# Graph network, sorting stage: the three counting matmuls of a group write three column groups of one bank, and one operation scans a batch

## The edit

The counts of the three parts c = 0, 1, 2 are written to partitions 32c to 32c + 8 of one bank, in place of partitions 0 to 8 of three banks. The bank is set to zero once. One scan covers partitions 0 to 72 (CNT = 73), with the rows between the parts unused. The capped sums are then written by three operations each, one for a part, back to the places where they were.

```diff
-            restart = sb("restart", [BG, IB, TG], F32, early)
+            restart = sb("restart", [P, IB, TG], F32, early)
...
-            x_run = sb("x_run", [BG, VB * IB, TG], F32, early)
+            x_run = sb("x_run", [P, IB, TG], F32, early)
...
-        cnt_ps = psum[0:BG, VB:2 * VB, 0:IB * TG]
+        CNT = 32 * (VB - 1) + BG
+        cnt_ps = psum[:, VB + 1, 0:IB * TG]
...
+            step(V.memset(cnt_ps, 0.0))
...
                 v.wait_ge(counted, b + 1)
-                for c in range(VB):
-                    V.tensor_tensor_scan(x_run[:, c * IB:(c + 1) * IB, :].rearrange("p i t -> p (i t)"),
-                                         restart[:, :, :].rearrange("p i t -> p (i t)"),
-                                         cnt_ps[:, c, :], 0.0, ALU.mult, ALU.add).then_inc(scanned, 1)
+                V.tensor_tensor_scan(x_run[0:CNT, :, :].rearrange("p i t -> p (i t)"),
+                                     restart[0:CNT, :, :].rearrange("p i t -> p (i t)"),
+                                     cnt_ps[0:CNT, :], 0.0, ALU.mult, ALU.add).then_inc(scanned, 1)
...
-                v.wait_ge(scanned, (VB + 1) * (b + 1))
-                V.tensor_scalar(over[0:BG, :], x_run[:, :, TG - 1], -float(C), 0.0, ALU.add, ALU.max).then_inc(over_set, 1)
-                V.tensor_scalar(xy[0:BG, b % 2, :, :], x_run[:, :, :], float(CS + P), -float(P), ALU.min, ALU.add).then_inc(x_set, 1)
+                v.wait_ge(scanned, 2 * (b + 1))
+                for c in range(VB):
+                    V.tensor_scalar(over[0:BG, c * IB:(c + 1) * IB], x_run[32 * c:32 * c + BG, :, TG - 1], -float(C), 0.0,
+                                    ALU.add, ALU.max).then_inc(over_set, 1)
+                for c in range(VB):
+                    V.tensor_scalar(xy[0:BG, b % 2, c * IB:(c + 1) * IB, :], x_run[32 * c:32 * c + BG, :, :], float(CS + P),
+                                    -float(P), ALU.min, ALU.add).then_inc(x_set, 1)
...
                 if k == 0 and b:
-                    pe.wait_ge(scanned, (VB + 1) * b)
+                    pe.wait_ge(scanned, 2 * b)
                 for c in range(VB):
-                    last = mm(cnt_ps[:, c, :], onecol[:, k, :],
+                    last = mm(cnt_ps[32 * c:32 * c + BG, :], onecol[:, k, :],
                               oh[:, q % (LEAD + 1), c * IB:(c + 1) * IB, :].rearrange("p i t -> p (i t)"),
                               start=k == 0, stop=k == BG - 1)
...
-                pe.wait_ge(over_set, b + 1)
+                pe.wait_ge(over_set, VB * (b + 1))
...
-                pe.wait_ge(x_set, b + 1)
+                pe.wait_ge(x_set, VB * (b + 1))
```

## The program it belongs to

```python
# x: (6250, 64); src, dst: (106250,) edges with self loops, sorted by dst
h = x @ W_in + b_in
for each of 4 layers:
    m = silu(concat(h[src], h[dst]) @ eW1 + eb1)
    m = silu(m @ eW2 + eb2)
    agg = segment_sum(m, src, num_segments=6250)
    z = silu(concat(h, agg) @ nW1 + nb1) @ nW2 + nb2
    h = h + z
return layernorm(x + h @ W_out + b_out)
```

## The kernel as it stood

| what | before |
|---|---|
| time, median of 3 | 4742.83 us (4742.35 to 4744.67) |
| profiled execution: time, span | 4743.13 us, 4741.2 us |
| TensorE busy between 200 and 700 us, by windows of 100 us | 94.9 to 95.6 us of each 100 |
| VectorE busy in the same windows | 63.4 to 66.8 us of each 100 |
| granted TensorE clock in them | 0.53 to 0.59 |
| granted TensorE clock at 1000 to 1200 us, in the layers | 1.00 |
| TensorE idle in all, 140 to 770 us | 33.8 us |
| scan of 9 x 510 (L638), 18 of them | 1178 ns median |
| `xy` of 9 x 1530 (L647), `over` of 9 x 51 (L646), 6 each | 939 ns, 198 ns median |
| one group, start of one count to the next, at 401.05 us | 11.48 us |
| VectorE's work behind one rank, 405.19 us to the end of `picks` | 7.26 us |
| count of batch 0 (27 matmuls), start and busy time | 130.84 us, 7.74 us |
| first three scans, start and busy time | 139.35 us, 3.41 us |
| first `overflow` starts, first `rank` starts | 143.22 us, 146.20 us |

### One profiled run, no edit

The page is one execution under the profiler, slowest core; times in us unless marked ns, Lnnn a source line. Parts: engine busy times, 40 slices in busy tenths (PEclk is TensorE's granted clock), DMA queues, the critical chain, the costliest instruction groups (busy, mean ns, idle before and its releaser), DMA issues.

```text
span 4741.2 us, 152666 instructions
## 1 busy us (share of the span) xinstructions
PE 4125.9 (87%) x61334; PEld 3444.7 (73%) x61934; DVE 3611.0 (76%) x6183; ACT 1882.5 (40%) x3570; POOL 385.8 (8%) x517
## 2 busy tenths in 40 slices
PE   4899995189999994999999948999999489999994
PEld 4577774178888872788888727888887278888872
DVE  3666667389999982899999827999998289999983
ACT  1000000155555542555555424555554245555540
POOL 1000000110000001100000011000000110000000
PEclk8555555599999996999999969999999699999996
DMA  2000000244555531445555314455554145555531
GB/s 57 0 0 0 0 0 8 50 145 152 152 154 152 151 109 44 147 152 152 153 153 151 106 43 143 152 152 152 152 153 111 43 145 154 151 153 152 152 99 27
DMA packets 408932, 512.61 MB, mean 108 GB/s; under 512 B 141932, under 2 KB 199309, under 8 KB 408717
## 3 DMA queue, kind: packets, MB, share of 16 engines
q1 hardware_dynamic: 396917, 501.52, 35.7%
q0 software_dynamic: 7040, 7.10, 1.1%
q10 hardware_dynamic: 4860, 2.48, 0.2%
HBM read 493.12 MB, written 17.82 MB: 108 GB/s over the span
## 4 chain that ended last, share of the span: by engine, by line
PE 81%; issue 11%; DVE 3%; POOL 1%; DMA 1%; ACTq 1%; ACT 0%; POOLq 0%; DVEq 0%; SPq 0%
PE psum L1045 81%; ACTq L926 1%; POOL tab_a L512 1%; POOL tab_b L517 1%; DMA aggT<-in_x_dram 0%; DVE oh L631 0%; DMA spill_g<-dst_table,spill_at 0%; DMA gath<-dst_table,g_idx 0%; DVE a_i L655 0%; DMA records<-rec,pos_i 0%; DVE recv L705 0%; DVE osd L660 0%; POOL gath L496 0%; ACT xT L945 0%; DVE spill_d L698 0%
## 5 line engine op out<-in xcount | busy, mean ns | idle before, releaser
L1045 PE MATMUL psum<-w_sb,s 128*128 128x128 f32 x7208 | 969.5, 275 | 32.8 <-ACT s L1027 1.1
L1010 ACT ACTIVATE msg<-psum 128x512 f32<-128x512 f32 (+1 forms) x1000 | 554.3, 554 | 1079.7 <-PE psum L1045 1079.7
L1045 PE MATMUL psum<-pick,rows 125*64 125x512 bf16 (+1 forms) x6000 | 780.1, 368 | 218.2 <-ACT rows L991 218.2
L1045 PEld LDWEIGHTS psum<-w_sb,s 128*128 128x128 f32 x7208 | 949.1, 192 | 22.1 <-ACT s L1027 1.6
L1045 PEld LDWEIGHTS psum<-pick,tab_b 128*64 128x64 bf16 x36000 | 840.7, 113 | 164.8 <-issue 1.5
L1045 PE MATMUL psum<-pick,tab_b 128*64 128x80 bf16 (+5 forms) x36000 | 859.1, 199 | 0.0
L1045 PE MATMUL psum<-msg,pick_t 128*128 128x192 bf16 x7200 | 816.4, 254 | 12.0 <-DVE msg L848 12.0
L843 DVE TENSOR_TENSOR msg_r<-msg 128x512 f32<-128x512 f32 (+1 forms) x1000 | 636.2, 636 | 202.8 <-ACT msg L1014 191.0
L818 DVE TENSOR_SCALAR pick<-ids_bc,part 128x2048 bf16<-128x2048 bf16 (+1 forms) x1000 | 700.1, 700 | 51.7 <-DMA ids_bc<-dst_rows_d 41.9
L1000 ACT ACTIVATE s<-psum 128x512 f32<-128x512 f32 (+1 forms) x1000 | 556.6, 557 | 323.0 <-PE psum L1045 322.5
L1045 PEld LDWEIGHTS psum<-msg,pick_t 128*128 128x128 bf16 x7200 | 636.9, 147 | 51.2 <-issue 13.3
(11 more groups left out here) (226 smaller groups left out, 2564.9 us busy)
## 6 DMA issues: line engine op xcount, KB each, us to landing
ids_bc<-src_rows_d SPq DMA_DIRECT2D x800, 256.0 KB, 3.1
ids_bc<-dst_rows_d SPq DMA_DIRECT2D x800, 256.0 KB, 3.6
ids_bc<-src_rows_d SPq DMA_DIRECT2D x200, 128.0 KB, 2.7
ids_bc<-dst_rows_d SPq DMA_DIRECT2D x200, 128.0 KB, 3.1
msg<-dst_table SPq DMA_DIRECT2D x216, 32.0 KB, 1.7
src_table<-pick SPq DMA_DIRECT2D x40, 156.2 KB
dst_table<-pick SPq DMA_DIRECT2D x40, 156.2 KB
spill_g<-dst_table,spill_at POOLq DMA_INDIRECT x200, 3.1
```

The lines of the kernel that those rows point to most:

```text
L1010: A.activation(msg[:, s, 0:tiles, :].rearrange("p t e -> p (t e)"), z_ps[:, s, 0:tiles * EH], ACT.Silu).then_inc(msg_set, 1)
L1045: return nc.tensor.matmul(o, a, b, start=start, stop=stop)
```

## Timing with the edit

Faster: a run takes 0.7% less time than it did.

| | before | after |
|---|---|---|
| time, median of 5 | 4744.67 us (4742.35 to 4745.77) | 4709.45 us (4694.50 to 4717.02) |
| ratio, 95% interval | | 0.993 (0.9911 to 0.995) |
| profiled execution, span | 4741.2 us | 4698.3 us |

The kernel became 35.2 us faster by the medians. Its times scatter over 22.5 us. To see where the time went, the span is cut at two instructions that both kernels have: the start of `flag_m` on VectorE, just ahead of the first one-hot tile, and the start of the last `place` matmul. The second row of each kernel is another execution, profiled later.

The account below looks back on a forecast made before the run. The prediction took TensorE, busy about 95 of every 100 us, to bound the sort. Counts saving 37 to 40 us and scans 1 us net made 38 to 41 us less: 4703 us, range 4694 to 4718 us.

Parts of the forecast that it names:

- Point 1: TensorE's counts in the sort: three matmuls run together, one step of 0.43 to 0.5 us per count, 37 to 40 us saved.
- Point 2: Ranks in the sort: the granted clock could lose its short stretches above half, costing 5 to 9 us.
- Point 3: Scans at batch ends: only the first shows; 2.4 us saved, split operations about 0.5 and clearing about 0.6 us back.
- The small loss that was expected at the five later batch ends: After the five waits in the sort, where rank ends about when picks is ready: a small loss, likely, no size given.
- Point 4: Whole kernel: 38 to 41 us less in sum, 4703 us predicted; faster by over 0.2% had chance 0.92.
- The strongest way to the other side: Sort: three groups not together, clock at half throughout, split and clearing operations add up; about 4755 us, no separate chance.

## Review

### Why the prediction was right in its direction and its main term, and short by one term

**The main cause** of the measured gain is that three counting matmuls, sent to three column groups of the array, run at the same time. TensorE bounds the sort, and a count held it for 0.52 us in place of 1.37 us. With that part of the change alone, three scans and single operations as before and nothing cleared, the sort from `flag_m` to the last place took 618.0 us; with the whole change 617.6 and 617.7 us; before 647.3 and 647.8 us.

**Point 1: a count shrinks from 1.37 to between 0.43 and 0.5 us, read off the layers, where six matmuls in two column halves took 0.84 us in place of some 1.26.** Right in the mechanism, with 0.02 us more than the upper end: 0.52 us. The reading of the layers compared unlike things, the length of six matmuls with its tail (0.84 us) and six steps without one (six times 0.22 us is 1.32). From the start of those six to that of the next matmul it is 0.68 us (1103.72 to 1104.40), about half of 1.32, so the layers bear out the step even better than was said. 42 counts lie between the first and the last place; the steps from count to rank fell there from 57.6 to 22.2 us in sum, by 35.4 us. One more count lies just ahead of the first place. That is 36 us in place of the 37 to 40 of the forecast. The Trainium skill, on the page "TensorE: Matmul & The Clock Gate", section "Measured speedup vs the span model", gives 2.38 times for three column tiles; this case's traces show 1.37 / 0.52 = 2.6 times, and 1.25 / 0.52 = 2.4 times against serial counts of 73 columns.

**Point 2: the clock could lose its short full-speed stretches and cost 5 to 9 us on the ranks.** This was named but left out of the sum, and that was the step that failed. It happened in each of the three traces with concurrent counts: the granted clock between the first and the last place was 0.50, against 0.55 in both traces of before. The rank matmuls went from 195.5 to 203.3 us of busy time, 7.8 us; in the second pair of traces it was 7.5 us. The busy time holds tails that overlap what follows. By the time from the first matmul of a rank to the start of place, summed from the first place to the last, the ranks went from 128.1 to 133.5 us in the first pair and from 128.9 to 133.6 us in the second: 5.4 and 4.7 us lost. The steps into the counts grew by 0.9 us, about half of it the longer wait at the batch ends. So 35.4 - 5.4 - 0.9 = 29.1 and 35.4 - 4.7 - 0.9 = 29.8 us are left, and the stretch from the first to the last place shrank by 29.1 and 29.9 us. The first rank, ahead of the first place, lost 0.9 and 1.4 us more. In all the clock cost about 6 us, inside the 5 to 9 us that had been named for it. With the counts made serial again, on tiles of 73 columns, and everything else of the change kept, the clock was 0.57 and the ranks took 191.7 us; with narrow serial counts, before the change, it was 0.55. So it is the concurrent counting that takes the fast stretches away. Why the chip grants them in one case and not in the other isn't settled: the busy share of TensorE is the same 96%, and no run here separates what decides it.

**Point 3: the single scan is hidden but for the first batch, 1 us more in sum.** Right in kind, a little smaller in size. The waits for the one-hot tile at five batch ends stayed at 25 us. From `flag_m` to the first rank matmul the traces show 19.9 and 20.0 us before, 19.3 and 19.2 us after: 0.6 to 0.8 us gained. The clearing of the bank (0.48 us) and the split operations pay back most of the two scans. From `flag_m` to the first place only 0.2 to 0.6 us of gain are left (30.3 and 29.9 us before, 29.7 twice after), though a concurrent count saves 0.84 us there too, since the first rank lost its 0.9 to 1.4 us to the clock. The small loss that was expected at the five later batch ends, with no price, was 0.6 us of wait for the one-hot tile (24.8 to 25.4 us). It isn't there with the column groups alone (24.8 us) and is there with serial counts and the single scan (25.4 us), so it comes with the scan and the split operations and not with the shorter counts.

**Point 4: 4703 us.** The sum of 38 to 41 us should have been 30, which is about 4713 us from 4743. The median of the first five runs was 4709.45 us, and of five later ones 4713.90 us; before, it was 4744.67 and, in the later runs, 4739.48 us. These differences of 35 and 26 us lie around the 30 us that the sort shows in both pairs of traces. The rest is no work of the change, and so it was partly chance that the first median came within 7 us of the forecast: the stretch ahead of the sort took 117.6 or 126.2 us with it and 118.1 or 126.3 us without it, depending on whether the clock rose near 100 us (0.83 with the change and 0.80 without, from 100 to 110 us) or not (0.50 in the other trace of each), and the layers behind the sort varied from 3963.1 to 3969.2 us in all traces. The range of 4694 to 4718 us held the time.

The strongest way to the other side, about 4755 us, needed the three groups not to run together. They did; only its second part, a clock at half all through the sort, came true.

**What nobody forecast** is that the narrow counts also cost something before the change. In the kernel before, with only the counting tile widened from 9 to 73 columns, the kernel took 4730.17 us beside 4742.94 us (ratio 0.9974, 0.9961 to 0.9988), and 606 us from the first place to the last in place of 617 us. The change keeps at least the part of that cost that lies ahead of a count (7.58 us from place to count) and earns more than it: 588 us.

### What to carry to other kernels

Where TensorE bounds and several matmuls have few output rows, put them on output partitions 0, 32 and 64: here three took little more time than one (0.52 us, against a step of 0.42 us). Alternate narrow and wide matmuls as seldom as possible; if the narrow ones can't run together, try a wider stationary tile with empty columns, as 73 in place of 9 did it here. And when a change shortens TensorE's work at a granted clock between its two levels, put the loss of that clock into the sum for all its other clock-bound work, as a term with a chance, and not only beside it.

### What the hardware showed that was not expected

- Going from wide matmuls (114 and 128 output rows) to ones of 9 output rows and back cost TensorE 0.09 us ahead (7.58 against 7.49 us from place to count) and 0.12 us behind (1.37 against 1.25 us), in a stretch at 1.2 GHz. Where no count stands between, late in the sort, rank starts 7.48 us after place in both kernels. The Trainium skill, "TensorEngine Tiling (Array Packing)", section "Key Properties", says that changing the tiling mode drains the engine. These 0.21 us a group fit that, though no trace here shows the mode of a matmul or the drain itself.
- An engine 96% busy stayed at 1.2 GHz from the first to the last place (0.50 through 589 us), and the same 96% with serial counts got 0.55 to 0.57.
- Place, matmuls of 144 columns read with a stride, took 412.8 to 413.5 us at granted clocks from 0.50 to 0.57, while the rank matmuls ranged from 191.7 to 203.3 us. Of the two, a lower clock cost only the ranks.
- A scan of 510 elements took as long on 73 partitions (1212 ns) as on 9 of the same bank (1206 ns in the kernel with the column groups alone).
